# A decoder layer on one core: sixteen projection slots a group, an earlier value copy, paired scores in the last group, and four loads a group

## What was changed

The plan's last product (the second half of the keys) is cut in three pieces instead of two, so that 16 steps fill 16 slots. The upper and lower parts of the next weights are made at the step of the last piece instead of one step later. VectorE takes the extrema of a unit in two pairs of heads, with the value copy ("turn") between them; the lower parts of q and k are made behind the extrema of the second pair. In the last group, which has no next one (`alone`), scores are made and taken in pairs of heads. The reading stage writes each rotated feature twice, side by side, instead of 16 features and 16 zeros for each head, into one scratch tensor with an upper and a lower part; the second attention loads q, the upper keys, the lower keys and the values of a group with one load each.

```diff
-    last.then_inc(A.scores_ready, 1)
+    last.then_inc(A.scores_ready, len(heads) // 2)
...
+            if not alone:
+                score_products(pe, A, Q, g, s, range(H4))
         for pair in range(2):
+            if alone:
+                score_products(pe, A, Q, g, s, PAIRS[pair])
             beside(2 * s + pair)
...
+    def peaks(s, pair):
+        dve.wait_ge(A.scores_ready, g * 2 * UNITS + 2 * s + pair + 1)
+        extrema(dve, A, C, s, PAIRS[pair], scale)
...
         if not ended:
-            dve.wait_ge(A.scores_ready, g * UNITS + s + 1)
-            extrema(dve, A, C, s, range(H4), scale)
-        beside(2 * s)
+            peaks(s, 0)
+            if not alone:
+                beside(2 * s, "turn")
+                peaks(s, 1)
+                beside(2 * s, "product")
         if late:
             for j in (0, 1):
                 lift(dve.tensor_copy, A, *late, j, dve)
-        if not ended:
+        if alone:
+            inverses(s, 0)
+            peaks(s, 1)
+        elif not ended:
             inverses(s, 0)
...
-        if not ended:
+        if not ended and not alone:
             inverses(s, 1)
         if late:
             lift(dve.tensor_copy, A, *late, 2, dve)
-        beside(2 * s + 1)
+        if alone:
+            inverses(s, 1)
+        beside(2 * s + 1, "turn")
+        beside(2 * s + 1, "product")
...
-PIECES = (2, 2, 3, 2, 2, 2)
+PIECES = (2, 2, 3, 2, 2, 3)
...
-SPLIT_STEP = tuple(PLAN.index(("product", 3 + n, PIECES[3 + n] - 1, PIECES[3 + n])) + 1 for n in range(3))
+SPLIT_STEP = tuple(PLAN.index(("product", 3 + n, PIECES[3 + n] - 1, PIECES[3 + n])) for n in range(3))
...
-                        dve.tensor_tensor(qk_pad[j][:, :, 0:8], rot[:, :, 0, :], rot_cross[:, :, 0, :],
-                                          ALU.subtract)
-                        dve.tensor_tensor(qk_pad[j][:, :, 8:16], rot[:, :, 1, :], rot_cross[:, :, 1, :],
-                                          ALU.add).then_inc(E["rotated"], 1)
+                        for half, op in ((0, ALU.subtract), (1, ALU.add)):
+                            ins = dve.tensor_tensor(
+                                qk_twice[j][:, :, half],
+                                rot[:, :, half, :].unsqueeze(3).broadcast_to((P, 32, 8, 2)),
+                                rot_cross[:, :, half, :].unsqueeze(3).broadcast_to((P, 32, 8, 2)), op)
+                        ins.then_inc(E["rotated"], 1)
...
-        LOADS = 3 * 2 * H4 + 1
+        LOADS = 4
...
-                    hi, lo = scratch["qk_hi"], scratch["qk_lo"]
-                    for dst, parts, c in ((q.q, (hi, lo), g), (q.kh, (hi, hi), g + 4), (q.kl, (lo, lo), g + 4)):
-                        for head in range(H4):
-                            for n, src in enumerate(parts):
-                                at = 32 * head + 16 * n
-                                sp.dma_start(dst[at:at + 16, :].bitcast(F32), src[c, 32 * head:32 * head + 16]
-                                             ).then_inc(loaded[r], 16)
+                    both = scratch["qk"][:, g].rearrange("n (f two) t -> two f n t", two=2)[0]
+                    for dst, src in ((q.q, both), (q.kh, scratch["qk"][0, g + 4]), (q.kl, scratch["qk"][1, g + 4])):
+                        sp.dma_start(dst[:, :].bitcast(F32), src).then_inc(loaded[r], 16)
```

More of the change, by code:

```diff
@@ L255, with fused_tensor @@
 PAIRS = ((0, 1), (2, 3))
-def fused_tensor(pe, A, Q, before, C, g, ended=False, beside=nothing, inputs_ready=nothing, values_ready=nothing):
+def fused_tensor(pe, A, Q, before, C, g, ended=False, alone=False, beside=nothing, inputs_ready=nothing,
+                 values_ready=nothing):
     for s in range(PV_LAG if ended else UNITS):
@@ L263, in fused_tensor @@
             inputs_ready(g, s)
-            score_products(pe, A, Q, g, s, range(H4))
+            if not alone:
+                score_products(pe, A, Q, g, s, range(H4))
         for pair in range(2):
+            if alone:
+                score_products(pe, A, Q, g, s, PAIRS[pair])
             beside(2 * s + pair)
@@ L295, in fused_scalar, with fused_vector @@
             lift(act.copy, A, *at, H4 - 1, act)
-def fused_vector(dve, A, C, g, r, scale, out_hi, out_lo, out_free, ended=False, beside=nothing):
+def fused_vector(dve, A, C, g, r, scale, out_hi, out_lo, out_free, ended=False, alone=False, beside=nothing):
     def inverses(s, pair):
@@ L627, in group @@
                     fused_tensor(pe, A, sets[r], sets[1 - r], C, g,
-                                     beside=(lambda step: beside(g + 1, step)) if has_next(g, 1) else nothing,
+                                     alone=not has_next(g, 1),
+                                 beside=(lambda step: beside(g + 1, step)) if has_next(g, 1) else nothing,
                                      inputs_ready=inputs_ready, values_ready=values_ready)
@@ L699, in _, with beside @@
                                       ALU.subtract).then_inc(x_lo, 1)
-                def beside(p, r, step):
-                    if step >= len(PLAN):
+                def beside(p, r, step, wanted):
+                    if step >= len(PLAN) or PLAN[step][0] != wanted:
                         return
@@ L723, in group @@
                     fused_vector(dve, A, C, g, r, scale, oh, ol, out_free,
-                                     beside=(lambda step: beside(g + 1, 1 - r, step)) if has_next(g, 1) else nothing)
+                                     alone=not has_next(g, 1),
+                                 beside=(lambda step, kind: beside(g + 1, 1 - r, step, kind))
+                                 if has_next(g, 1) else nothing)
                 for step in range(len(PLAN)):
-                    beside(0, 0, step)
+                    beside(0, 0, step, PLAN[step][0])
                 over_groups(dve, SELF_GROUPS, group)
@@ L817, in cross_read @@
         yn, ynt = two("yn", [P, 3 * HID], F32), two("ynt", [P, 6, P], F32)
-        qk_pad, v_pad = two("qk_pad", [P, 32, 32], F32), two("v_pad", [P, 16, 32], F32)
+        qk_pairs, v_pad = two("qk_pairs", [P, 32, 32], F32), two("v_pad", [P, 16, 32], F32)
+        qk_twice = [t[:, :, :].rearrange("p h (s f n) -> p h s f n", s=2, n=2) for t in qk_pairs]
         qk_hi, qk_lo = two("qk_hi", [P, 8, P], F32R), two("qk_lo", [P, 8, P], F32R)
@@ L884, in step @@
                         at = bass.ds((s - 3) * P, P)
-                        for ready, dst, src in ((E["qk_hi_ready"], scratch["qk_hi"], qk_hi),
-                                                (qk_lo_ready, scratch["qk_lo"], qk_lo)):
+                        for ready, dst, src in ((E["qk_hi_ready"], scratch["qk"][0], qk_hi),
+                                                (qk_lo_ready, scratch["qk"][1], qk_lo)):
                             sp.wait_ge(ready, s - 3 + 1 + (2 if ready is qk_lo_ready else 0))
@@ L927, in step @@
                         for c in range(8):
-                            last = pe.transpose(T[:, c, :], qk_pad[(r - 3) % 2][:, 4 * c:4 * c + 4, :].rearrange(
+                            last = pe.transpose(T[:, c, :], qk_pairs[(r - 3) % 2][:, 4 * c:4 * c + 4, :].rearrange(
                                 "p a b -> p (a b)"), C.ident[:, :])
@@ L977, in _ @@
                     act.copy(woh[:, c, :], woraw[:, c % RAW, :]).then_inc(wo_hi, 1)
-                act.wait_ge(padded, 4)
+                act.wait_ge(padded, 2)
                 def step(s, r, active):
@@ L1078, in _ @@
             def _(pool):
-                for t in (*qk_pad, *v_pad):
+                for t in v_pad:
                     pool.memset(t[:, :, :], 0.0).then_inc(padded, 1)
@@ L2173, in decoder_layer @@
             ("o_hi", (SELF_GROUPS, P, TOK)), ("o_lo", (SELF_GROUPS, P, TOK)), ("x1", (NT, P, D)),
-            ("qk_hi", (8, P, TOK)), ("qk_lo", (8, P, TOK)), ("v", (NT, P, 512)),
+            ("qk", (2, 8, P, TOK)), ("v", (NT, P, 512)),
             ("y", (X_GROUPS, P, TOK)), ("x2", (NT, P, D)))}
```

## The program it belongs to

```python
def _L0_attn_ref(x, Wq, bq, Wk, bk, Wv, bv, Wo, bo):      # x (2, 512, 1024), 32 heads of 32
    q = (x @ Wq.T + bq).reshape(b, l, h, hd).transpose(0, 2, 1, 3)   # k, v alike
    scores = jnp.einsum('bhqd,bhkd->bhqk', q, k) / math.sqrt(hd)
    scores = jnp.where(causal, scores, -jnp.inf)
    att = jax.nn.softmax(scores, axis=-1)
    out = jnp.einsum('bhqk,bhkd->bqhd', att, v)
    return out.transpose(0, 2, 1, 3).reshape(b, l, d) @ Wo.T + bo
...
# then: residual and layer norm; rat_read; q, k, v projections of 256 features, 16 heads of 16
    q = rope(q, pos)                     # [x1*cos - x2*sin, x2*cos + x1*sin], halves of 8 features
    k = rope(k, pos)
    scores = jnp.einsum('bqhd,bkhd->bhqk', q, k) / np.sqrt(HD).astype(np.float32)
    # causal mask, softmax, values as above; then rat_write, and a gated feed-forward part
```

## Where the time went without the edit

| | |
|---|---|
| time, median of 3 runs | 1747.4 us (1743.57 to 1749.47) |
| the profiled execution's own time | 1748.65 us |
| its span | 1746.9 us |
| TensorE (PE) busy | 1477.4 us, 85% |
| VectorE (DVE) busy | 1028.9 us, 59% |
| ScalarE (ACT) busy | 657.6 us, 38% |
| GpSimd (POOL) busy | 393.8 us, 23% |
| mean granted TensorE clock | 0.911 |
| highest DMA rate in one of the 40 slices of the span | 273 GB/s |

### One profiled run, no edit

One profiled execution on the slowest core, in us unless ns is written; L12 is line 12 of the kernel. 1 busy time (PEld: TensorE's weight loads), 2 busy tenths in 40 slices (PEclk: granted clock), 3 DMA queues, 4 the chain that ended last, 5 costly groups with the idle time before them and its releaser, 6 DMA issues. The chain is left out here.

```text
span 1746.9 us, 25973 instructions
## 1 busy us (share of the span) xinstructions
PE 1477.4 (85%) x8930; PEld 1124.0 (64%) x8930; DVE 1028.9 (59%) x2252; ACT 657.6 (38%) x1560; POOL 393.8 (23%) x513
## 2 busy tenths in 40 slices
PE   6999989999973899729885797854999999999994
PEld 4677767777752677625553665634777777777773
DVE  2355545555563456417885758566666666666657
ACT  3355445455452111116663554543222222222212
POOL 1354444445352244303330001100000000000004
PEclk9999989999985899758997798976999999999997
DMA  4101101110003665241307111004221222222207
GB/s 169 37 2 62 62 20 45 61 61 2 26 26 111 213 179 156 85 127 53 97 17 273 40 24 49 25 24 145 68 66 61 72 72 72 72 72 72 60 1 193
DMA packets 74332, 134.06 MB, mean 77 GB/s; under 512 B 8662, under 2 KB 47592, under 8 KB 73448
## 3 DMA queue, kind: packets, MB, share of 16 engines
q1 hardware_dynamic: 72488, 124.16, 21.7%
q0 software_dynamic: 1728, 8.39, 2.5%
HBM read 94.78 MB, written 33.55 MB: 73 GB/s over the span
## 5 line engine op out<-in xcount | busy, mean ns | idle before, releaser
L1882 PE MATMUL ffn_GU<-x2h,ffn_hi 128*128 128x512 f32 x704 | 277.6, 394 | 3.6 <-issue 3.6
L1882 PE MATMUL ffn_GU<-x2l,ffn_hi 128*128 128x512 f32 x704 | 275.1, 391 | 0.0
L338 POOL TENSOR_TENSOR sa_probs<-sa_probs,sa_inverse 128x128 f32<-128x128 f32 (+3 forms) x256 | 179.7, 732 | 248.4 <-DVE sa_inverse L303 248.4
L588 PE MATMUL sa_projected<-xh,wh 128*128 128x512 f32 x384 | 165.7, 432 | 27.7 <-DVE xl L698 12.1
L1991 ACT ACTIVATE ffn_gate<-ffn_GU,ffn_scales 128x512 f32<-128x512 f32 x44 | 30.3, 689 | 345.7 <-PE ffn_GU L1882 345.7
L240 ACT ACTIVATE sa_probs<-sa_S,sa_shift 128x128 f32<-128x128 f32 (+3 forms) x256 | 131.9, 524 | 71.1 <-DVE sa_shift L250 66.3
L588 PE MATMUL sa_projected<-xh,wl 128*128 128x512 f32 x384 | 157.5, 410 | 0.0
L231 DVE COPY sa_probs_t<-sa_T 128x128 f32<-128x128 f32 (+2 forms) x192 | 88.0, 485 | 117.3 <-PE sa_T L206 116.6
L588 PE MATMUL sa_projected<-xl,wh 128*128 128x512 f32 x384 | 157.0, 409 | 0.0
L1898 PE MATMUL Y<-ffn_hi,ffn_hh 128*128 128x512 f32 x352 | 144.3, 410 | 11.5 <-DVE ffn_raw L2112 3.9
L1882 PEld LDWEIGHTS ffn_GU<-x2h,ffn_hi 128*128 128x128 f32 x704 | 132.7, 188 | 31.9 <-issue 3.9
(11 more groups left out here) (245 smaller groups left out, 2887.2 us busy)
## 6 DMA issues: line engine op xcount, KB each, us to landing
ffn_raw<-in_ffn SPq DMA_DIRECT2D x66, 512.0 KB, 3.7
wraw<-in_wqkv SPq DMA_DIRECT2D x24, 512.5 KB, 5.7
scratch_o_hi<-oh SPq DMA_DIRECT2D x8, 512.0 KB, 2.7
scratch_o_lo<-ol SPq DMA_DIRECT2D x8, 512.0 KB, 3.9
woraw<-in_wo SPq DMA_DIRECT2D x8, 512.0 KB, 5.2
oh_t<-scratch_o_hi SPq DMA_DIRECT2D x8, 512.0 KB, 4.7
ol_t<-scratch_o_lo SPq DMA_DIRECT2D x8, 512.0 KB, 6.1
x_t<-in_x SPq DMA_DIRECT2D x8, 512.0 KB, 6.4
```

The costliest lines, as they stand in the source:

```text
L338: last = pool.tensor_tensor(p, p, A.inverse[:, u % RING, j:j + 1].broadcast_to((P, n)), ALU.mult)
L588: last = pe.matmul(bank[:, :], w[:, m, c, :], x[:, c, at], start=(k == 0), stop=(k == len(terms) - 1), skip_group_check=True)
L1882: last = pe.matmul(bank, w[s][m][:, c * P:(c + 1) * P], x[:, c, at], start=(n == 0), stop=(n == len(terms) - 1))
```

## Timing with the edit

The kernel now needs 0.89% less time.

The changed kernel took 1729.09 us (median of 7 runs, 1726.03 to 1735.45), the kernel before 1747.1 us (median of 7, 1735.8 to 1749.47). The ratio is 0.9911, 95% interval 0.9885 to 0.9937: 11 to 20 us less. The profiled execution has a span of 1727.1 us against 1746.9 us.

A forecast was written before the change was run, and what follows sets the result against it. Outside the unchanged feed-forward part, the prediction took TensorE's waits to set the end; its terms, -10 - 8 + 2 - 3 + 4 - 7 = -22 us, brought 1747.1 us to 1725 us, range 1714 to 1737 us.

The forecast's parts named there:

- The gap of 1.4 us at the end of a group: First attention, seven groups: TensorE's wait before a group's last transposes should go, 7 x 1.4 = 10 us saved.
- The earlier value copy: First attention: the value copy stands behind two extrema instead of four, so most 0.7 us waits vanish, 8 us saved.
- Draining the bank of the projections at the group's border: First attention: the bank must be drained at each group's border, covered by transposes and scores, at most 0.3 us each, 2 us lost.
- the prediction's way to a slower kernel: Rotations colliding with GpSimd cost 16 us, border stalls 21 us, against 28 us of gains: near 1757 us; chance of slower 0.03.
- the last group, with scores in pairs: Last group of first attention: scores in pairs gain perhaps 3 us from VectorE's idle gaps.
- The wider rotations: Reading stage: two rotation results double from 256 to 512 elements, likelier 0.55 us more a tile, 8 x 0.55 = 4 us lost.
- Four loads instead of 25: Second attention's start: four issues under 2 us, transfer 7.7 us, against 15.3 us to the first score; about 7 us saved.
- the sum of -22 us: Whole kernel: the predicted gains and losses added, -10 - 8 + 2 - 3 + 4 - 7 = -22 us.

## Afterwards

### Why the prediction was right, and where its terms were not

The forecast was 1725 us, in a range of 1714 to 1737; the kernel took 1729.1 us. The kernel before had TensorE wait for VectorE at three places in each loaded group of the first attention (one that has the next group's projections beside it): once at the end of the group, for copies of probabilities, and twice (in the first group once) for the copy of the values. The change removed these waits, and that is the main cause of the gain: the seven loaded groups went from 433.3 to 408.6 us, of which 18.6 us are idle time of TensorE. With the old plan of slots (15 steps of projections for 16 slots) and the old place of the value copy (behind the extrema of all four heads) both put back, and all the rest of the change left in, they took 430.0 us and the kernel 1754.2 us, 0.64% slower than before the change (ratio 1.0064, 1.0037 to 1.0091).

- The gap of 1.4 us at the end of a group was predicted to go, for 10 us. It went, with 10.0 us of waits. With the old plan alone put back all of it came back, and the loaded groups were 8.0 us longer, since six waits for ScalarE's copies that came with the new plan (2.3 us) left again. The prediction named two causes side by side, the empty slot filled and the split of the keys behind the probability copies. Only the second counts: with the old 15-step plan and the split merely moved behind the copies, the loaded groups took 408.7 us, against 408.6 with all slots used.
- The earlier value copy was predicted to save 8 us. The loaded groups had 13 such waits before, 8.9 us, and none after: right. With the copy alone put back behind all four extrema the groups were 7.8 us longer, but that the number is so near is luck: only seven of the waits came back, 4.9 us. The new plan of slots removes the others too.
- Missing from the sum: the clock. Of the 24.7 us by which the loaded groups became shorter, 6.1 are busy time of TensorE (407.8 to 401.7 us for the same matmuls). The trace of before shows the granted clock fall to 0.50 for some 3.5 us behind three ends of groups and once at the start of the stage; half of that time is lost, by estimate 1.7 us each. With both parts put back two such falls were there, and with either part alone none; only behind the third group, where the program's loop turns and TensorE waits, the clock falls in every kernel. There is one trace of each kernel, so the waits as the cause of the falls are likely and not shown. The Trainium skill's page "TensorE: Matmul & The Clock Gate", section "A second HAM failure mode: psum-queue depth-cycling", says that frequent short idles between groups of matmuls can make the clock oscillate. By that, the traces agree: no single wait at those places was longer than 1.5 us.
- Put back together the two parts cost 21.4 us and not 8.0 + 7.8 = 15.8. Of the 5.6 us more, 3.6 are idle time, the value waits that either part removes, and 2.1 are busy time.
- Draining the bank of the projections at the group's border was put at 2 us, and at 3 us a group in the prediction's way to a slower kernel. No wait is recorded there, except behind the third group, the border of the program's loop (1.9 us, 3.7 before); instead six waits of 0.4 us for ScalarE's probability copies appeared, some 37 us into a group, 2.3 us in all.
- The step that failed: "the last group, with scores in pairs, gains perhaps 3 us from VectorE's idle gaps". It lost 10.0 us (46.7 to 56.7). TensorE's idle time in it did not shrink (10.2 us before, 10.5 after), and its busy time grew from 36.5 to 46.3 us: two heads' scores take it as long as four (0.28 us for two against 0.29 us for four at 256 columns), so that score matmuls were busy for 16.2 us instead of 7.5. With all four heads' scores made and taken at once again the group took 47.6 us; with only VectorE's new order kept, 50.6 us. A part of the 10 us stands beside the lower clock of that execution, 0.67: where pairs ran at 0.75, the clock of the 47.6 us, the group took 53.8 and 55.1 us, 6 to 7.5 us more.
- The wider rotations were priced at 0.55 us a tile, 4 us. TensorE's wait for them grew by 4.1 us (11.6 to 15.7). The price came from two tiles that run with GpSimd idle; the other six run beside GpSimd's norm and take 2.8 us or more instead of 0.8, but doubling the width added 0.5 us there too, and not the 2 us of the way to a slower kernel. The reading stage up to the first load grew by only 1.7 us in the profiled execution (206.4 to 208.1), TensorE's busy time being 2.1 us less at a clock of 0.88 instead of 0.86; in six other kernels with the same stage it took 209.2 to 211.3 us, 2.8 to 4.9 us more than in the one trace of before.
- Four loads instead of 25 were priced at 7 us and saved 5.9: from the first load to the first score 9.4 us instead of 15.3. The prediction's own terms, under 2 us of issuing and 7.7 us of transfer, leave 5.6 us and not 7 when one follows the other. So it was: the last issue began 1.8 us after the first, and the score came 7.6 us after that.

So the sum of -22 us stood near the measured -18 us partly by luck, because two misses met: 9 us too little for the loaded groups (-24.7 against -16 with the border), and 13 us too much hope for the last group.

### What to carry to other kernels

On an in-order engine, an instruction that waits for a late producer also holds back the ready work behind it: look for such a wait ahead of the copies that free another engine's buffers, and move it behind them before refilling schedules. Before splitting batched matmuls into finer steps to shorten a wait, look whether the batch ran in parallel in the array, since then the parts cost as much as the whole each. And price a wait of TensorE with the stretch behind it: read the granted clock there, and put parts back together as well as one by one, since a wait that either part removes shows only when both are back.

### What the runs showed of the hardware

In the two traces with three short waits of TensorE in each loaded group, one of 1.4 us and two of 0.7 us (one in the first group), the granted clock fell to 0.50 behind some ends of groups, three in one trace and one in the other, and once at the start of the stage. With only the wait of 1.4 us (loaded groups 416.6 us) or only one of 0.7 us a group (416.4 us) it stayed at 1.00 in these places.

VectorE's rotations, which read both operands from SBUF, took 1.29 us for two of 512 elements with GpSimd idle (the row at 729.33), and 3.34 us beside GpSimd's norm (timeline of the changed kernel):

```profile
705.36 1.80 POOL L1121 TENSOR_TENSOR yn<-yn,gamma 128x768 f32<-128x768 f32 x1 [1.56 <-DVE yn L1091]
...
706.57 3.34 DVE L1045 TENSOR_TENSOR qk_pairs<-rot,rot_cross 128x512 f32<-128x512 f32 x2
707.24 2.13 POOL L1123 TENSOR_TENSOR yn<-yn,beta 128x768 f32<-128x768 f32 x1
```

At half the width, in the kernel before, two took 0.8 us with GpSimd idle and 2.8 us beside the norm (timeline of the kernel before):

```profile
721.44 0.87 DVE L1024 TENSOR_TENSOR qk_pad<-rot,rot_cross 128x256 f32<-128x256 f32 x1
...
722.23 2.02 DVE L1026 TENSOR_TENSOR qk_pad<-rot,rot_cross 128x256 f32<-128x256 f32 x1
```

So GpSimd's work beside them cost 2 us a tile at either width, and the width 0.5 us. Why was not tried.
